# The root of the variance on ScalarE and GpSimd, and a skip term put into its bank by transposes

### Which function is being tuned?

```python
h = relu(adj @ x @ gcn_w + gcn_b)
h = (h - mean(h)) * rsqrt(var(h) + 1e-5) * ln_g + ln_b
xc, z = split(h @ w_in)
u = silu(causal_conv4(xc) + conv_b)
dt_low, B, C = split(u @ w_xp)
dt = softplus(dt_low @ w_dt + b_dt)
for t in range(N):
    state = exp(dt[t] * A) * state + dt[t] * B[t] * u[t]
    ys[t] = state @ C[t]
y = (ys + u * D_skip) * silu(z)
x = x + y @ w_out
```

### What was edited?

The refinement of the root moves from VectorE (behind state 3) to GpSimd (behind its input for state 6), as seven ops in place of five and an added epsilon; ScalarE's logarithm reads the variance itself and takes epsilon as a bias. ScalarE multiplies u by the skip weight, into a tile of its own, and TensorE puts that tile into the y banks by transposes against the identity; the diagonal matrices are gone. Some places in the order shift: taking the nodes, the root, the second half of u, the addition of the output, and the share of the aggregation that TensorE does between states 1 and 4.

```diff
 def mamba(...):
+            pool.memset(eps[:, :], LN_EPS).then_inc(zeroed, 1)
+
+            def refine_root(f):
+                n = 7 * f
+                pool.wait_ge(y0_ready, 2 * f + 2)
+                pool.nop(nofuse=True)
+                pool.tensor_scalar(var[:, :], mv[:, :, 1], LN_EPS, None, ALU.add).then_inc(root_step, 1)
+                pool.tensor_tensor(tmp[:, :], y0[:, :], y0[:, :], ALU.mult).then_inc(root_step, 1)
+                pool.wait_ge(root_step, n + 2)
+                pool.nop(nofuse=True)
+                pool.tensor_tensor(tmp[:, :], tmp[:, :], var[:, :], ALU.mult).then_inc(root_step, 1)
+                pool.wait_ge(root_step, n + 3)
+                pool.nop(nofuse=True)
+                pool.tensor_scalar(tmp[:, :], tmp[:, :], -0.5, 1.5, ALU.mult, ALU.add).then_inc(root_step, 1)
+                pool.wait_ge(root_step, n + 4)
+                pool.nop(nofuse=True)
+                pool.tensor_tensor(rstd[:, :], tmp[:, :], y0[:, :], ALU.mult).then_inc(root_step, 1)
+                pool.wait_ge(root_step, n + 5)
+                pool.nop(nofuse=True)
+                pool.tensor_tensor(shift[:, :], mv[:, :, 0], rstd[:, :], ALU.mult).then_inc(root_step, 1)
+                pool.wait_ge(root_step, n + 6)
+                pool.nop(nofuse=True)
+                pool.tensor_scalar(shift[:, :], shift[:, :], -1.0, None, ALU.mult).then_inc(root_step, 1)
...
                 for n in range(ST):
                     times_b(c, q, n)
+                    if front and n == 6:
+                        refine_root(c + 1)
                     if n - LAG in ON_POOL:
                         times_c(c, n - LAG)
...
             def var_root(f):
-                act.wait_ge(var_ready, f + 1)
-                act.activation(lnv[:, :], var[:, :], ACT.Ln).then_inc(y0_ready, 1)
+                act.wait_ge(ln_step, 8 * f + 8)
+                act.activation(lnv[:, :], mv[:, :, 1], ACT.Ln, bias=eps[:, :]).then_inc(y0_ready, 1)
...
             def normalize(f):
-                act.wait_ge(ln_step, 13 * f + 13)
+                act.wait_ge(root_step, 7 * f + 7)
...
+            def skip_terms(f, q):
+                act.wait_ge(u_ready, f + 1)
+                for h in range(2):
+                    act.activation(du[:, h, :], us[:, q, h, :], ACT.Copy, scale=skip[:, h:h + 1]).then_inc(du_ready, 1)
...
             def front_step(f, q, u):
-                if u == 4:
+                if u == 5:
                     take_nodes(f)
-                if u == 8:
+                if u == 7:
                     var_root(f)
...
-                if u == 18:
+                if u == 19:
                     take_u(f, q, 1)
                     silus(f, q)
...
+                if u == 22:
+                    skip_terms(f, q)
...
             def gcn_stats(f):
...
-                dve.wait_ge(ln_step, n + 8)
-                dve.tensor_scalar(var[:, :], mv[:, :, 1], LN_EPS, None, ALU.add).then_inc(var_ready, 1)
-
-            def refine_root(f):
...
-                    if front and n == 3:
-                        refine_root(c + 1)
-                    if back and n == 8:
+                    if back and n == 9:
                         add_out(c - 1)
...
             def skip_input(c, q):
...
+                pe.wait_ge(du_ready, 2 * c + 2)
                 for h in range(2):
                     for t in range(BT):
-                        pe.matmul(y_bank[:, h, t * P:(t + 1) * P], us[:, q, h, t * P:(t + 1) * P], diag_skip[:, h, :],
-                                  start=(t == 0), stop=False, skip_group_check=True)
+                        pe.matmul(y_bank[:, h, t * P:(t + 1) * P], du[:, h, t * P:(t + 1) * P], m.ident[:, :],
+                                  start=(t == 0), stop=False, is_transpose=True, skip_group_check=True)
...
-            FILL = (2, 14, 4, 4, 8, 0, 0, 6, 2, 4, 8, 4, 12, 8, 4, 0)
+            FILL = (2, 18, 8, 4, 0, 0, 0, 6, 2, 4, 8, 4, 12, 8, 4, 0)
```

More of the change, by code:

```diff
@@ L540, in __init__ @@
         self.pick, self.minus64, self.minus96 = sb("pick", P, ST * P, dt=BF16), sb("minus64", P, P, dt=BF16), sb("minus96", P, P, dt=BF16)
-        self.spread, self.diag_skip = sb("spread", 2 * ST, P), sb("diag_skip", P, 2, P)
+        self.spread = sb("spread", 2 * ST, P)
         self.consts_in, self.made, self.decay_ready, self.w_ready = (
@@ L591, in on_vector @@
                           ALU.mult).then_inc(self.w_ready, 1)
[L592 to L595, removed]
+        dve.wait_ge(self.w_ready, 1)
 def mamba(nc, m, a, weights, tag, fused):
@@ L610, in mamba @@
         conv_w, conv_b, w_cbr, w_dt, b_dt, decay = w.conv_w, w.conv_b, w.w_cbr, w.w_dt, w.b_dt, w.decay
-        pick, minus64, minus96, spread, diag_skip = w.pick, w.minus64, w.minus96, w.spread, w.diag_skip
+        pick, minus64, minus96, spread, skip = w.pick, w.minus64, w.minus96, w.spread, w.skip
         KQ = QT * W
@@ L622, in mamba @@
         bx, ps = sb("bx", [P, LAG, 2, W]), sb("ps", [P, LAG, 2, W])
+        du = sb("du", [P, 2, W])
         yg, y_t = sb("yg", [P, 2, W]), sb("y_t", [P, 2, W])
-        state = sb("state", [P, UN])
+        state, eps = sb("state", [P, UN]), sb("eps", [P, 1])
         if fused:
@@ L638, in mamba @@
         blk_ready, turned, s_ready = sem("blk_ready"), sem("turned"), sem("s_ready")
-        var_ready, y0_ready, ln_step, hn_ready = sem("var_ready"), sem("y0_ready"), sem("ln_step"), sem("hn_ready")
-        halo, u_ready, z_ready = sem("halo"), sem("u_ready"), sem("z_ready")
+        root_step, y0_ready, ln_step, hn_ready = sem("root_step"), sem("y0_ready"), sem("ln_step"), sem("hn_ready")
+        halo, du_ready, u_ready, z_ready = sem("halo"), sem("du_ready"), sem("u_ready"), sem("z_ready")
         b_ready, c_step, soft_step, dt_ready = sem("b_ready"), sem("c_step"), sem("soft_step"), sem("dt_ready")
@@ L796, in body @@
                     step_size(c + 1, 1 - q)
+            refine_root(0)
             step_size(0, 0)
@@ L837, in take_h_t @@
                 if isinstance(f, int) and f == 0:
-                    act.wait_ge(zeroed, 2)
                     act.sem_inc(halo, 1)
@@ L973, in _ @@
             take_block(1)
+            act.wait_ge(zeroed, 3)
             for u in range(UN):
@@ L982, in _ @@
                 norm_on_vector(dve)
-            dve.wait_ge(zeroed, 2)
+            dve.wait_ge(zeroed, 3)
             def scans(c, n):
@@ L1015, in gcn_stats @@
             def gcn_stats(f):
-                n = 13 * f
+                n = 8 * f
                 dve.wait_ge(misc_free, use(f, GCN) + 1)
@@ L1052, in body @@
                         gcn_stats(c + 1)
-                    if front and n == 3:
-                        refine_root(c + 1)
-                    if back and n == 8:
+                    if back and n == 9:
                         add_out(c - 1)
             gcn_stats(0)
-            refine_root(0)
             chunks(dve, body)
```

### What did one profiled run look like?

How to read it: one execution, slowest core, us unless ns; L and a number is a source line. 1 busy time by engine, 2 the same in 40 slices (tenths; PEclk the granted TensorE clock), 3 DMA queues, 4 the chain that set the end, 5 groups by cost and what they waited for, 6 DMA issues and landing times. The chain is left out here.

```text
span 1536.5 us, 22196 instructions
## 1 busy us (share of the span) xinstructions
PE 1094.8 (71%) x6856; PEld 729.8 (47%) x6904; DVE 1154.1 (75%) x1582; ACT 787.2 (51%) x1310; POOL 631.7 (41%) x307
## 2 busy tenths in 40 slices
PE   0467667777673979898887979889676350099995
PEld 0243333444341435565555656555545250088884
DVE  5788888899886158989989899998989646613323
ACT  3755555545554356575565756657574253123333
POOL 4011111111110067887867878777879041300000
PEclk9998998998986989999999999999897665599998
DMA  8488888998872262342524324152221000145551
GB/s 259 151 324 322 317 320 314 342 336 316 324 263 86 69 217 92 123 140 69 181 77 150 117 98 149 63 175 81 69 84 55 4 1 0 68 145 165 155 171 49
DMA packets 63301, 247.45 MB, mean 161 GB/s; under 512 B 8072, under 2 KB 8720, under 8 KB 50256
## 3 DMA queue, kind: packets, MB, share of 16 engines
q1 hardware_dynamic: 47392, 217.87, 42.2%
q10 hardware_dynamic: 15840, 28.84, 4.9%
HBM read 217.19 MB, written 29.49 MB: 161 GB/s over the span
## 5 line engine op out<-in xcount | busy, mean ns | idle before, releaser
L993 DVE TENSOR_TENSOR_SCAN agg<-ps,state_fast,bx_fast 128x512 f32<-128x512 f32 x320 | 390.1, 1267 | 61.4 <-POOL bx_fast L777 34.2
L777 POOL TENSOR_TENSOR bx_fast<-dtu_fast,bbc_fast 128x1024 f32<-128x1024 f32 x160 | 374.6, 2360 | 103.2 <-DVE agg L993 100.1
L951 ACT ACTIVATE ps<-dts_fast,decay_fast 128x512 f32<-128x512 f32 x320 | 217.0, 686 | 127.8 <-DVE agg L993 115.5
L257 ACT ACTIVATE sign_out<-adj 128x2048 bf16<-128x2048 uint32 x100 | 191.0, 1910 | 150.5 <-DVE bits L281 150.3
L290 DVE TENSOR_TENSOR masked<-bits,ps 128x1024 bf16<-128x1024 fp8e4 x200 | 235.6, 1218 | 24.1 <-DVE bits L281 20.1
L328 PE MATMUL ps<-h_halves,masked 128*128 128x257 f16 x1600 | 232.1, 292 | 11.0 <-DVE masked L290 10.2
L454 PE MATMUL ps<-h_halves,bits_l 128*128 128x257 f16 x1600 | 178.1, 274 | 70.8 <-DMA bits_l<-adj_compact 70.8
L1174 PE MATMUL ps<-bits_fast,h_halves 128*128 128x512 fp8e4 x800 | 200.4, 392 | 24.6 <-DVE h_halves L159 24.1
L454 PEld LDWEIGHTS ps<-h_halves,bits_l 128*128 128x128 fp8e4 x1600 | 156.5, 98 | 92.3 <-issue 71.0
L316 PE MATMUL ps<-y_block,yt 16*128 16x512 bf16 x400 | 82.5, 417 | 164.6 <-DVE masked L290 90.1
L328 PEld LDWEIGHTS ps<-h_halves,masked 128*128 128x128 bf16 x1600 | 148.4, 103 | 87.1 <-issue 42.7
(11 more groups left out here) (260 smaller groups left out, 1218.8 us busy)
## 6 DMA issues: line engine op xcount, KB each, us to landing
adj<-in_adj SPq DMA_DIRECT2D x100, 1024.0 KB, 5.7
bbc_fast<-b_rows SPq DMA_DIRECT2D x80, 512.0 KB, 4.3
adj_compact<-bits ACTq DMA_DIRECT2D x100, 256.0 KB, 5.2
bits_fast<-adj_compact SPq DMA_DIRECT2D x40, 640.0 KB, 4.3
bits_l<-adj_compact SPq DMA_DIRECT2D x40, 640.0 KB, 4.0
cbc_fast<-b_rows SPq DMA_DIRECT2D x40, 256.0 KB, 4.0
x_cur<-in_x SPq DMA_DIRECT2D x1, 2560.0 KB, 9.8
h_block<-in_L_gnn_h SPq DMA_DIRECT2D x10, 256.0 KB, 5.6
```

The costliest lines, as they stand in the source:

```text
L257: act.activation(junk[:, k % 2, :], adj[:, k % RING, :].bitcast(U32), ACT.Sign, accum_out=m.nz[:, bass.ds(ib * NCH + k, 1)]).then_inc(coun ...
L777: pool.tensor_tensor(bx[:, n % LAG, :, :], dtu[:, :, :], bbc[:, n // 2 % 4, n % 2, :].unsqueeze(1).to_broadcast([P, 2, W]), ALU.mult).then ...
L951: act.activation(da[u % 3], dts[:, q, h, :], ACT.Exp, scale=decay[:, h * ST + n:h * ST + n + 1]).then_inc(a_ready, 1)
L993: dve.tensor_tensor_scan(hs[:, n % LAG, h, :], da[u % 3], bx[:, n % LAG, h, :], state[:, u:u + 1], ALU.mult, ALU.add).then_inc(scan_done, 1)
```

### How fast was the old version?

| what | before |
|---|---|
| time, median of three | 1542.04 us |
| the profiled execution: its own time, its span | 1538.48 us, 1536.5 us |
| granted TensorE clock, mean | 0.893 |
| VectorE busy over the span | 1154.1 us (75%) |
| TensorE busy over the span | 1094.8 us (71%) |
| ScalarE busy over the span | 787.2 us (51%) |
| GpSimd busy over the span | 631.7 us (41%) |
| from the first to the last scan input on GpSimd | 551.3 to 1186.6 us |

### What was predicted before the run?

The prediction took VectorE to bound the ten state-space chunks; the root's three long ops, 5.1 us in each of nine chunks, made 46 us, of which it took 40, giving 1,502 us, between 1,480 and 1,528.

### What happened to the run time?

Change in run time: -4.1%.

The kernel after the change takes 1476.53 us, the median of four runs (1475.9 to 1477.66), against 1540.12 us for the kernel before beside it: a ratio of 0.9587 with a 95% interval of 0.9567 to 0.9607, or 63.6 us less. The forecast had 1,502 us with a range down to 1,480; the direction was right, and the gain is more than half as large again as the 40 us that it took.

The account below looks back on a forecast made before the run.

Parts of the forecast that it names:

- one pair of timeline lines: VectorE's root op from 898.99 ends at 901.27, just after GpSimd's 128x1024 product ends at 901.25; it seems held until then.
- The term put at nothing: State-space chunks: TensorE swaps eight products for eight transposes, about even; no gain counted for these or for shifted places.
- The sum for the root: VectorE, nine chunks: three long ops of 2.28 + 1.38 + 1.41 = 5.1 us a chunk, 46 us, all on the path.
- The deduction: State-space chunks: some gain comes back as waits for ScalarE and TensorE, so 40 of the 46 us are taken.
- The way to slower: GpSimd: seven steps of 2.36 us, 16.5 a chunk against 11 idle; about 1,590 us; chance of slower 0.06.
- What the copies cost: ScalarE: two copies a chunk, at most about 0.7 us each, against 103.6 us of idle time before its exponentials.

### Why was the prediction right in direction and too small in size?

**The main cause.** VectorE set the pace of the state-space stage, and the root's tiny ops held it: in nine chunks they took 51.5 us and 1.5 us of gaps. With the root alone moved to GpSimd the kernel took 1487.3 us against 1540.8, 53.5 us less; with the root alone put back into the new kernel it took 1531.8 us against 1476.5. That is 84% of the 63.6 us (53.5 / 63.6).

**Why they were dear: held, not slow.** The prediction read from one pair of timeline lines that VectorE's op seemed to wait until GpSimd's product was through. The runs showed it: thirty unrelated ops of 128x4 with both operands in SBUF took 1,212 ns each on average and made the new kernel 29.9 us longer, and the same thirty with one operand in PSUM took 131 ns and cost nothing, though 29 of them ran inside a GpSimd product. Of the thirty in SBUF, the ten that met no GpSimd product took 0.13 to 0.14 us, and each of the others ended within 0.03 us of the end of such a product. In the kernel before, the three ops of the root that met no GpSimd product took 162 to 170 ns. This is what the Trainium skill says on the page "SBUF — State Buffer", section "Who interferes with whom": a VectorE instruction with two inputs in SBUF contends with a GpSimd instruction that reads SBUF, and the one that comes second is blocked until the first ends. The traces agree, with 2,275 ns for the second op of the refinement beside GpSimd products of 2,360 ns. The added epsilon, with one SBUF operand, was long too (1,561 ns on average), and in the trace of before each of its nine ended within 0.04 us of the end of a GpSimd product; no run took it by itself.

**The steps that failed.** The prediction took 40 us off, and 63.6 us went. Of the 23.6 us between them, about 10 are the skip term and the shifted places, which it put at nothing; 7 are a sum for the root that was too small (46 in place of 53 us); 6 are a deduction for waits that should come back (46 to 40 us). The root's full 53 us without a deduction would have given about 1,489 us, inside the range; only with the first of these steps does the time fall below it.

**The term put at nothing: the skip term and the places.** The prediction called the skip term about even and said nothing of the places. The new kernel with the old root is 9.0 us faster than the kernel before (ratio 0.9906 to 0.9959), and moving the root alone leaves 10.1 of the 63.6 us. The skip term alone brought 3.4 us (ratio 0.9964 to 0.9992); through which wait is not settled, as VectorE's waits barely differ in its trace. The places alone brought 6.3 us by the medians and 3.7 us by the ratio, not clear of zero in that run. Its trace shows an exchange: the addition of the output, one state later, no longer waits for TensorE (14.6 us gone), and the scans wait 8.1 us more for ScalarE; the difference is 6.5 us. By the medians the parts add up, 53.5 + 3.4 + 6.3 = 63.2 of 63.6 us; that they do so to half a microsecond is luck, given the spread of the last one.

**The sum for the root, too small by 7 us.** It took the three long ops, 5.1 us a chunk. The three short ones (0.5 us a chunk) and the gaps between the steps (0.17) were left out, and the added epsilon was taken from a window of six, at 1,410 ns, where all nine average 1,561. All together it is 53.0 us, and the run with the root alone moved measured 53.5.

**The deduction: "I take 40 of the 46 us", since some of the gain should come back as waits for ScalarE and TensorE.** It didn't. With the root alone moved, VectorE's waits in the stage were 49.8 us against 51.4 us before. Both engines had room that the shorter chunks used up: TensorE's idle time at the C rows (the matmuls that spread one state's row of C over the partitions) fell from 64.4 to 35.8 us, for 82 recorded matmuls in both traces, and ScalarE's ahead of the decay factors from 127.8 to 103.3 us. An engine that mostly waits for the bottleneck follows it when it gets faster, until its own work fills the shorter chunk. The prediction saw less room than there was: its 47.8 us at the C rows, 5.3 a chunk, came from a row with 74 matmuls where the same line has 109 weight loads, so the waits ahead of the 35 missing ones are not in it.

**The way to slower.** The prediction's strongest rival had each of the seven steps on GpSimd last as long as one of its products, 2.36 us. They took 0.19 to 0.23 us, and the seven of them 2.2 us a chunk, well within the 11 us a chunk that GpSimd had idled before its products.

**What the copies cost.** ScalarE's two copies a chunk took 708 ns each, as estimated, and with the skip term alone changed the scans waited 26.2 us for ScalarE, as before.

### What carries over to other kernels?

When a tiny op shows microseconds on the engine that sets the pace, look at what ran beside it before pricing the move: here it was another engine's large product, and the cost was the hold, which goes with the op. Sum all that leaves the bottleneck, the short ops and gaps too, over the whole stage, and deduct for returning waits only where a row shows that the next engine is already full; here none came back. After the move GpSimd has only 19.4 us of idle time left ahead of its 160 input products, so a second move of this kind would have to count them.

### What did the runs show of the hardware that was not expected?

VectorE's 128x4 product with both operands in SBUF took 132 ns where it met no GpSimd product and up to 2,334 ns where it met one, and 124 to 158 ns with one operand in PSUM. The hold never lasted longer than one GpSimd product (about 2,360 ns), even where those follow one another without a gap. GpSimd's own ops of 128x4 took 194 to 233 ns, hardly more than the 162 to 170 ns that VectorE's took undisturbed, and a dependent step on it came every 0.35 us.
